# A prologue put in another order: context and K/V weights first, x in 96-token transfers, LN1 dealt by row parity

### Which function is being tuned?

```python
def attn(q, latent_kv, Wq, Wkv, Wout):        # q: layernorm(x), 16 heads of 64
    qp = q @ Wq.T
    k, v = split(latent_kv @ Wkv.T, 2, axis=-1)
    scores = einsum('bhqd,bhkd->bhqk', heads(qp), heads(k)) / sqrt(64)
    p = softmax(where(tril, scores, lowest), axis=-1)
    return merge(einsum('bhqk,bhkd->bhqd', p, heads(v))) @ Wout.T

x = x + tanh(g_xattn[0]) * attn(layernorm(x), ctx_512, Wq, Wkv, Wout)
x = x + tanh(g_ffn[0]) * ffn(layernorm(x), w1, w2)   # 1024 -> 4096 -> 1024
```

### What was edited?

Context and the K/V weights of blocks 0 and 1 are loaded first. Each x of a batch comes as a transfer of 96 tokens, and the last four tokens of four batches as one more transfer. K and V of both blocks stand ahead of LN1 on PE, and their V copies move to ScalarE, so that slots 0 and 3 lose K and V of block 1. ScalarE now sums the even batches and VectorE has the odd ones; VectorE does the statistics of both halves before the low parts, and PE turns both halves before the first Q. The magnitude of the context moves to the start of VectorE's list, that of V's weights from slot 1 to slot 2 and its transfer behind the first four tiles.

```diff
-        slot_units = {-2: [(0, "K", 0), (0, "K", 1), (0, "M", 0), (0, "V", 0), (0, "V", 1)],
+        slot_units = {-2: [(0, "K", 0), (0, "K", 1), (0, "V", 0), (0, "V", 1), (1, "K", 0), (1, "K", 1),
+                           (1, "V", 0), (1, "V", 1), (0, "M", 0)],
...
-            slot_units[s] = [(c, "K", 0), (c, "K", 1)]
+            slot_units[s] = [(c, "K", 0), (c, "K", 1)] if c > 1 else []
...
-            slot_units[s + 3] = [(c, "V", 0), (c, "V", 1)]
+            slot_units[s + 3] = [(c, "V", 0), (c, "V", 1)] if c > 1 else []
...
-        slot_units[2] = [MAX_V] + slot_units[2]
+        slot_units[3] = [MAX_V] + slot_units[3]
...
+        EVEN = S // 16 * 16
+        def x_loaded(e, b):
+            e.wait_ge(x_in[b], 16)
+            e.wait_ge(x_rest_in[b // HB], 16)
...
+            def load_x(half):
+                bs = slice(half * HB, (half + 1) * HB)
+                sp.dma_start(x_rows[EVEN:S, bs, :], x_tok[bs, EVEN:S, :].rearrange("b t f -> t b f"))\
+                    .then_inc(x_rest_in[half], 16)
+                for b in range(half * HB, (half + 1) * HB):
+                    sp.dma_start(x_rows[0:EVEN, b, :], x_tok[b, 0:EVEN, :]).then_inc(x_in[b], 16)
...
-            for b in range(4):
-                sp.dma_start(x_rows[:, b, :], x_tok[b]).then_inc(x_in[b], 16)
+            sp.dma_start(ctx_sb[:], ctx_t).then_inc(ctx_in, 16)
+            load_wkv(0)
+            load_wkv(1)
+            load_x(0)
             load_wq(0)
-            load_wkv(0)
-            sp.dma_start(ctx_sb[:], ctx_t).then_inc(ctx_in, 16)
-            for b in range(4, B):
-                sp.dma_start(x_rows[:, b, :], x_tok[b]).then_inc(x_in[b], 16)
+            load_x(1)
             load_wq(1)
-            load_wkv(1)
-            sp.dma_start(wv_all, wv).then_inc(wv_in, 16)
...
                 load_tile(n)
+            sp.dma_start(wv_all, wv).then_inc(wv_in, 16)
...
+            def copy_v(c, half):                       # on ScalarE
+                projected(act, (c, "V", half))
+                nc.scalar.copy(v_rows[:, c % 2, half * HB:(half + 1) * HB, :],
+                               bank[NUMBER[c, "V", half] % 3][0:S, :].rearrange("p (b f) -> p b f", b=HB))\
+                    .then_inc(v_out, 1)
...
-            ln1_sums(1)
-            ln1_sums(3)
+            copy_unit(0, "K", 0)
+            ln1_sums(0)
+            copy_unit(0, "K", 1)
+            ln1_sums(2)
+            copy_v(0, 0)
             ln1_root(0)
-            copy_unit(0, "K", 0)
-            copy_unit(0, "K", 1)
-            ln1_sums(5)
-            for m in range(4):
+            copy_v(0, 1)
+            ln1_sums(4)
+            copy_unit(1, "K", 0)
+            copy_unit(1, "K", 1)
+            ln1_sums(6)
+            copy_v(1, 0)
+            copy_v(1, 1)
+            ln1_root(1)
+            for m in range(5):
                 copy_xn(m)
             split_hi(0)
-            for m in range(4, KC):
+            for m in range(5, 2 * KC):
                 copy_xn(m)
-            ln1_sums(7)
-            ln1_root(1)
             copy_unit(0, "Q", 0)
-            for m in range(KC, 2 * KC):
-                copy_xn(m)
             split_hi(1)
...
-            ln1_stats(0)
-            ln1_stats(2)
+            ctx_magnitude()
+            ln1_stats(1)
+            ln1_stats(3)
+            ln1_norm(0)
             dve.wait_ge(consts_made, 4)
             largest(0)
-            ln1_norm(0)
-            ln1_stats(4)
+            ln1_stats(5)
+            ln1_stats(7)
+            ln1_norm(1)
             scale(0)
-            for m in range(3):
-                xn_low(m)
-            ln1_stats(6)
-            for m in range(3, KC):
+            for m in range(5):
                 xn_low(m)
             split_lo(0)
-            copy_v(0, 0)
-            copy_v(0, 1)
-            ln1_norm(1)
+            for m in range(5, 2 * KC):
+                xn_low(m)
             largest(1)
-            for m in range(KC, 2 * KC):
-                xn_low(m)
...
-            project(0, "K", 0)
-            project(0, "K", 1)
-            project(0, "M", 0)
+            for unit in slot_units[-2]:
+                project(*unit)
             turn_x(0)
-            project(0, "V", 0)
-            project(0, "V", 1)
+            turn_x(1)
             project(0, "Q", 0)
-            turn_x(1)
```

More of the change, by code:

```diff
@@ L159, in flamingo_layer @@
         x_in = [sem(f"x_in{b}") for b in range(B)]
+        x_rest_in = [sem(f"x_rest_in{half}") for half in range(2)]
         ctx_in, g_in = (sem(n) for n in ("ctx_in", "g_in"))
@@ L577, in ln1_sums @@
             def ln1_sums(b):
-                act.wait_ge(x_in[b], 16)
-                if b > 1:
-                    act.wait_ge(ln1_act, b // 2)
+                n = b // 2
+                x_loaded(act, b)
+                if n:
+                    act.wait_ge(ln1_act, n)
                 nc.scalar.activation(scratch, x_rows[:, b, :], ACT.Copy, accum_out=sums[:, 0, b:b + 1])\
                     .then_inc(act_own, 1)
-                act.wait_ge(act_own, b // 2 * 2 + 1)
+                act.wait_ge(act_own, 2 * n + 1)
                 nc.scalar.mul(tiny[:, 7, b:b + 1], sums[:, 0, b:b + 1], -1.0 / H).then_inc(act_own, 1)
-                act.wait_ge(act_own, b // 2 * 2 + 2)
+                act.wait_ge(act_own, 2 * n + 2)
                 nc.scalar.activation(scratch, x_rows[:, b, :], ACT.Square, bias=tiny[:, 7, b:b + 1],
@@ L837, in split_lo, with ctx_magnitude @@
                                                ALU.mult, ALU.subtract).then_inc(w_lo, 1)
+            def ctx_magnitude():
+                dve.wait_ge(ctx_in, 16)
+                link(nc.vector.tensor_reduce(wm[:, NJOB:NJOB + 1], region_c[:], AX.X, ALU.max,
+                                             apply_absolute_value=True))
             def v_magnitudes():
-                dve.wait_ge(ctx_in, 16)
                 dve.wait_ge(wv_in, 16)
-                nc.vector.tensor_reduce(wm[:, NJOB:NJOB + 1], region_c[:], AX.X, ALU.max, apply_absolute_value=True)
                 link(nc.vector.tensor_reduce(wm[:, NJOB + 1:NJOB + 2], wv_all, AX.X, ALU.max,
@@ L862, in ln1_stats @@
             def ln1_stats(b):
-                dve.wait_ge(x_in[b], 16)
+                x_loaded(dve, b)
                 for t in range(2):
@@ L870, in ln1_norm @@
                 hs = slice(half * HB, (half + 1) * HB)
-                even, odd = (slice(half * HB + i, (half + 1) * HB, 2) for i in range(2))
-                nc.vector.tensor_scalar(tiny[:, 7, even], mv[:, even, 0], -1.0, None, ALU.mult)
-                nc.vector.tensor_scalar(tiny[:, 0, even], mv[:, even, 1], LN_EPS, None, ALU.add)
+                own, summed = (slice(half * HB + 1 - i, (half + 1) * HB, 2) for i in range(2))
+                nc.vector.tensor_scalar(tiny[:, 7, own], mv[:, own, 0], -1.0, None, ALU.mult)
+                nc.vector.tensor_scalar(tiny[:, 0, own], mv[:, own, 1], LN_EPS, None, ALU.add)
                 dve.wait_ge(ln1_act, HB // 2 * (half + 1))
-                nc.vector.tensor_scalar(tiny[:, 0, odd], sums[:, 1, odd], 1.0 / H, LN_EPS, ALU.mult, ALU.add)\
+                nc.vector.tensor_scalar(tiny[:, 0, summed], sums[:, 1, summed], 1.0 / H, LN_EPS, ALU.mult, ALU.add)\
                     .then_inc(ln1_var, 1)
@@ L985, in _ @@
                         copy_v(c, half)
-                if s == 2:
+                if s == 3:
                     attn_scale()
@@ L991, in _ @@
                     largest(job_slot[s])
-                if s == 1:
+                if s == 2:
                     v_magnitudes()
```

### What did one profiled run look like?

The page is one execution under the profiler, slowest core; times in us unless marked ns, Lnnn a source line. Parts: engine busy times, 40 slices in busy tenths (PEclk is TensorE's granted clock), DMA queues, the critical chain, the costliest instruction groups (busy, mean ns, idle before and its releaser), DMA issues.

```text
span 481.4 us, 8020 instructions
## 1 busy us (share of the span) xinstructions
PE 434.9 (90%) x2934; PEld 266.1 (55%) x2934; DVE 291.2 (60%) x600; ACT 260.9 (54%) x584; POOL 155.6 (32%) x145
## 2 busy tenths in 40 slices
PE   0686998999887979899999999999998999999996
PEld 0374575756565747476656665455443456655553
DVE  2577685767869898873322842879896584122111
ACT  3464767676766767776457883677775541000000
POOL 1202012111157777871000002487558670000000
PEclk9978999999999999999999999999998999999999
DMA  7960386887328858579749733449987974100011
GB/s 231 296 251 1 120 284 236 305 289 304 126 83 329 300 206 313 179 256 344 279 157 339 248 132 132 123 149 254 224 219 207 252 141 86 71 35 34 37 54 37
DMA packets 51752, 92.19 MB, mean 192 GB/s; under 512 B 29664, under 2 KB 31712, under 8 KB 51584
## 3 DMA queue, kind: packets, MB, share of 16 engines
q1 hardware_dynamic: 51712, 91.67, 59.5%
HBM read 81.82 MB, written 3.28 MB: 177 GB/s over the span
## 4 chain that ended last, share of the span: by engine, by line
PE 59%; DVE 19%; ACT 6%; issue 5%; DMA 4%; POOL 4%; SPq 1%; ACTq 0%; POOLq 0%; DVEq 0%
PE pair L1190 22%; PE pair L1394 18%; PE pair L1222 6%; PE pair L1357 4%; DMA region_c<-ctx_t 3%; PE bank L1272 2%; DVE wm L808 2%; DVE h_part L1069 2%; DVE region_w L904 2%; POOL region_i L519 2%; ACT region_aw L734 2%; POOL region_i L539 2%; ACT region_q L665 2%; DMA region_aw<-region_c 2%; DVE region_w L836 1%
## 5 line engine op out<-in xcount | busy, mean ns | idle before, releaser
L1357 PE MATMUL pair<-region_w,region_q 128*128 128x512 fp8e4 (+1 forms) x448 | 89.8, 384 | 1.3 <-ACT region_aw L734 1.3
L519 POOL TENSOR_SCALAR region_i<-stage,wtot 128x1024 int16<-128x1024 f32 x64 | 74.5, 1175 | 47.0 <-DVE region_w L904 26.3
L1190 PE MATMUL pair<-region_x,region_w 128*128 128x400 f16 x384 | 71.7, 342 | 7.0 <-ACT region_h L614 5.1
L555 POOL TENSOR_TENSOR region_q<-region_q,srcp 100x400 f32<-100x400 f32 x32 | 38.0, 1188 | 112.7 <-DVE srcp L966 112.7
L1190 PE MATMUL pair<-region_aw 128*128 128x400 f16 x384 | 66.8, 333 | 0.0
L1357 PEld LDWEIGHTS pair<-region_w,region_q 128*128 128x128 bf16 (+1 forms) x448 | 39.3, 99 | 48.5 <-issue 2.7
L1190 PEld LDWEIGHTS pair<-region_x,region_w 128*128 128x128 f16 x384 | 37.0, 100 | 37.8 <-ACT region_h L614 8.7
L1190 PEld LDWEIGHTS pair<-region_aw 128*128 128x128 f16 x384 | 37.2, 98 | 26.3
L633 ACT ACTIVATE region_i<-stage 128x1024 bf16<-128x1024 f32 x45 | 47.7, 1060 | 5.4 <-DMA stage<-w 3.8
L1158 DVE TENSOR_TENSOR region_q<-pair,region_q 128x384 f32<-128x384 f32 (+1 forms) x16 | 9.2, 574 | 60.3 <-PE pair L1394 58.2
L1394 PE MATMUL pair<-region_aw,region_w 128*128 128x416 bf16 x256 | 45.2, 339 | 0.0
(11 more groups left out here) (159 smaller groups left out, 651.2 us busy)
## 6 DMA issues: line engine op xcount, KB each, us to landing
stage<-w SPq DMA_DIRECT2D x120, 512.0 KB, 4.7
region_w<-wq SPq DMA_DIRECT2D x8, 512.0 KB, 4.7
region_w<-wout SPq DMA_DIRECT2D x8, 512.0 KB, 4.7
region_w<-x_tok SPq DMA_DIRECT2D x8, 400.0 KB
region_x<-x_t SPq DMA_DIRECT2D x4, 800.0 KB, 7.2
region_w<-wkv SPq DMA_DIRECT2D x8, 256.0 KB, 4.3
out_t<-region_q SPq DMA_DIRECT2D x8, 208.0 KB, 1.9
out_t<-region_q SPq DMA_DIRECT2D x8, 192.0 KB, 1.9
```

The costliest lines, as they stand in the source:

```text
L519: nc.gpsimd.tensor_scalar(wint[:, int_slot(t), :], stage_tile(n), wtot[:, p // 2, 2:3], 0.0, ALU.mult, ALU.add).then_inc(w_int, 1)
L555: nc.gpsimd.tensor_tensor(sm[:, g % NSM], sm[:, g % NSM], srcp[:, g % 2, :].to_broadcast([S, HB, S]), ALU.mult).then_inc(normed, 1)
L1190: last = nc.tensor.matmul(out, wk[a], xk[b], start=(k == first and n == 0), stop=(k == final and n == 2))
L1357: last = nc.tensor.matmul(out[g * REST:g * REST + w, :], x, w1_q[:, j:j + 4, kk, :], start=(kk == 0), stop=(kk == KC - 1))
```

### How fast was the old version?

| what | value |
|---|---|
| median of 3 runs | 483.68 us (482.19 to 486.25) |
| profiled execution, its own time | 483.16 us |
| its span in the trace | 481.4 us |
| PE, VectorE, ScalarE, GpSimd busy | 434.9, 291.2, 260.9, 155.6 us |
| 0 to 12 us: PE, VectorE, ScalarE busy; DMA share | 0.00, 2.99, 4.59 us; 0.77 |
| 12 to 24 us | 7.55, 6.77, 5.32 us; 1.00 |
| 24 to 36 us | 10.52, 9.49, 7.31 us; 0.66 |
| 36 to 48 us | 7.82, 9.08, 5.01 us; 0.00 |
| 48 to 60 us | 12.00, 7.90, 8.66 us; 0.36 |
| 56 to 64 us | 7.42, 7.72, 5.78 us; 0.78 |
| 64 to 72 us | 7.64, 6.26, 5.99 us; 0.81 |

### What was predicted before the run?

Until the first score a chain, not an engine, was taken to bound the kernel. 483.7 - 6.5 (prologue) - 3.5 (slots 0 to 3) = 473.7 us; predicted 473.5 us, between 468.5 and 479.

### What happened to the run time?

New time over old: 0.9951, so close to no change.

The changed kernel takes 481.09 us (median of 17 runs, 479.42 to 483.27) against 483.86 us before; the ratio is 0.9951, 95% interval 0.9931 to 0.997. So the change is worth about 0.5%, 2 to 3 us, where 10 were forecast. The profiled execution has a span of 478.9 us, before 481.4.

A forecast was written before the change was run, and what follows sets the result against it.

The forecast's parts named there:

- The prologue: Ahead of the first scores: removing PE's 15.55 us wait for the context brings the first minimum near 45 us, 6.5 us earlier.
- the size of the transfers: In the prologue's queue: 96-token x transfers at about 1 us each, context plus weights of block 0 at 5 to 6 us.
- ScalarE's list: In the prologue: ScalarE's copies between LN1 sums partly pace PE's 16 to 18 us of K and V, ending near 22 us.
- The stretch behind LN1: From LN1 of half 1 ending near 27 us, through subtractions and two Q products, to the first minimum near 45 us.
- sixteen subtractions: Behind LN1 of half 1: at 0.5 us each, with the split of Wq between, they bind until about 37 us.
- Slots 0 to 3: First attention steps, 20.4 us before: K and V of block 1 leave, VectorE becomes the limit; 3.5 of 6.6 us counted.
- The rival that was named: ScalarE's in-order list delays the prologue and faster slots 0 to 3 wait for weights: about 485 us; no chance of its own.
- from slot 4 as forecast: Attention from slot 4 on: the order is the old one and should keep the lead gained before.

### Why was the prediction wrong?

The direction was right and the size was not: 473.5 us forecast, 481.09 measured. Two terms of the sum failed: the time saved in the prologue, ahead of the first scores, and the time saved in slots 0 to 3, the first steps of attention. Below, "lead" is the time by which a point of the program is reached earlier than in the kernel before, "first minimum" is the reduction of the first scores, which ends the prologue, and "turns" are PE's transposes of the normed rows.

**The prologue: 6.5 us forecast, 2.07 measured.** The step that failed is the size of the transfers. The reckoning was that 96-token transfers of x would take about 1 us each, so that LN1 (the first layernorm) of the second four batches would end near 27 us and the first minimum come near 45. The first and the fourth x were used at 10.60 and 15.23 us, 1.5 us apart each, the fifth at 20.93 and the last at 25.24, and LN1 ended at 31.34 us (the end of VectorE's norm), 4.3 us late. The rate of well-spread transfers (Wq, context, weights) had been carried over to rows of 96 tokens; but those moved at 267 GB/s, scarcely above the 257 GB/s of the 100-token rows, and unlike these they left hardly any DMA engine free for other transfers. With half the bytes of the last four x left out, the fifth x was used 2.8 us earlier and the last 2.1, the first minimum came at 47.62 us and the kernel took 478.68 us (ratio to the kernel before 0.9895, against 0.9951 of the change). With 100-token transfers again the last x came 1.9 us later, but the first minimum came at 49.23 us and the kernel took 482.45 us (0.9981). So the bytes of x in the queue set when LN1 can end, and cutting them otherwise did not gain the time that was counted on.

Of the 4.3 us, 1.4 belong to ScalarE's list. The forecast saw that it paces the K and V units, but not what the pacing costs: the copies of block 1 stood behind the sums of the fifth x, PE sat idle for 3.94 us, its granted clock fell to half, and the last V unit ended at 27.77 us where the forecast had PE done near 22; the square root of the norm stood behind the copy of that unit. With those copies ahead of the sums the root came 1.4 us earlier, the first minimum at 48.49 us, and the kernel took 480.14 us (0.9934). Then the last x's landing alone led to the root.

The stretch behind LN1 came out at the size that was forecast, 18.5 us (31.34 to 49.86) for 18, but in part by luck. The forecast had sixteen subtractions bind until the two Q products. In the trace they bind only until 36.1 us; from there to 40.4 us PE's turns of the second half do, which the forecast did not count, and most of that at half clock (33.5 to 40.3 us): 16 turns took 2.87 us, against 1.71 us at full clock in the kernel before. No run shows what that clock costs.

Another thing that the order gives away is also read from the traces alone: the norm of the second half began 5.9 us earlier (29.81 against 35.73 us), yet the first minimum came only 2.07 us earlier, since the turns, low parts and Q of the first half now stand behind that norm too, and were done ahead of it before.

**Slots 0 to 3: 3.5 us forecast, 0.1 left at slot 6.** The forecast took K and V of block 1 out of these slots, counted part of PE's work as time won, and named VectorE as the next limit. The units did leave, and the lead rose from 2.07 to 4.80 us at slot 2. All of the rise came in slot 1, which took 6.78 us before, 5.23 us with K and V of block 1 put back into slots 0 and 3, and 4.05 us after the change; so more of it goes with the two reductions that left that slot on VectorE (1.81 and 2.28 us) than with the units. With the units back the kernel took 481.81 us (0.9985): by the ratios their move is worth about 1.6 us, by the lead at the last slot (2.7 us without the move, 2.2 with it) nothing.

What took the lead away again are two things that the forecast's sum left out. At slot 3 the lead fell to 3.58 us. That slot starts behind a weight tile, which was asked for at 55.70 us and landed at 62.84 us; VectorE waited 1.06 us for it, so the 2.28 us reduction that moved into slot 2 did not set the time. With 100-token transfers the wait was 2.50 us, and slot 3 began later although slot 2 began earlier. Between slots 4 and 6 the lead fell from 3.61 to 2.17 us, and here it was PE's clock. Without V of block 1, PE had nothing to do in slot 3 for 4.05 us, the granted clock was 0.50 from 64.2 to 71.1 us, and K of block 2 took 4.15 us instead of 2.95. With 20 matmuls of no use in that gap the clock stayed at 1.00, the lead at slot 6 was 4.06 us, and the kernel took 478.89 us (0.9912).

**The rival that was named** (ScalarE's list and the weight stream take everything back, 485 us) did not come at that price, but both of its mechanisms were at work: ScalarE's list cost 1.4 us, and the wait for a weight tile goes with the 1.2 us of lead lost at slot 3.

The main cause of the small gain is thus twofold. x, 3.3 MB of it, still passes the queue slowly (267 GB/s from 9 to 15 us, 245 GB/s with what shares the queue from 15 to 25 us), and its last transfer is used at 25.24 us; with ScalarE's list behind the fifth x this kept 4.3 of the 6.5 us. And of the lead of 4.80 us at slot 2, 1.2 us went where slot 3 waits for a weight tile, and 1.4 us where the work taken out of slot 3 let PE's clock fall. From slot 6 on, not from slot 4 as forecast, the lead of 2.2 us stays to the last slot.

### What carries over to other kernels?

Before counting on a faster transfer, take the rate from a row of the same shape (as many partitions, as many bytes in each), not from a better-spread one, and ask which others share the queue: the question is when the last of them lands. When work is taken from an engine's list, look at what the gap does: here TensorE idled for 4 us, the work behind it ran at half clock, and the gap was worth less than its length. Follow a lead from stage to stage, and ask at each whether it ends in a wait, as here for a tile, that does not move with it. Order a helper's list so that copies which free another engine's banks stand ahead of long work that waits for a transfer.

### What did the runs show of the hardware that was not expected?

Transfers of 96 rows of 4 KB kept all the DMA engines busy and moved 267 GB/s; those of 100 rows kept them busy to 0.6 and moved 257 GB/s. The weight tiles, which have rows of the same size on 128 partitions, follow at 25 to 31 us with 412 GB/s. The Trainium skill, "DMA: Bandwidth & Descriptors", section "Why a DMA increments its semaphore by 16 and not by 1", says that 100 partitions go to 10 engines and 96 to 16; the trace agrees, with a share of 0.6 against 1.0 in the mean. More engines brought hardly more rate. By the Trainium skill, "SBUF — State Buffer", section "Door 1: The DMA port swizzle", the rate depends on how many of 16 ports the partitions reach, and partitions 0 to 63 reach only eight. By that, 96 rows load these eight ports as much as 128 rows do and would take as long, an estimate of 412 x 96/128 = 309 GB/s; 267 was measured.

While the transfer of the last four tokens, 64 KB to four partitions, was in the queue, all of it was slow: from 6 to 9 us the queue moved 193 GB/s in the mean, many slices fell to 55, and with 100-token transfers, without this one, the same stretch moved 271 GB/s. By the Trainium skill, "SBUF — State Buffer", section "Door 1: The DMA port swizzle", four partitions reach one port, at about 27 GB/s; 64 KB would take 2.4 us by that figure, an estimate. The slow slices in the trace run from about 6.6 to 8.1 us, which is shorter.

TensorE's granted clock fell to half in idle times of 3.94 us (in the prologue) and 4.05 us (slot 3), and stayed there from 23.3 to 30.1 us and from 64.2 to 71.1 us; in the first of these 16 V matmuls took 3.75 us instead of 1.8 to 1.9. It was at half once more from 33.5 to 40.3 us, behind an idle time of 1.80 us. Filled with work of no use, the gap in slot 3 left no fall.
